# Expert low halves moved and cut into pieces, and unread TensorE products, in a decoder layer

### What does this kernel compute?

```python
x = x + attn(layernorm(x), Wq, Wk, Wv, Wo)             # 32 query heads, 8 key heads of 64, causal
x = x + xattn(layernorm(x), ctx, W_q, W_k, W_v, W_o)   # out = W_o (XQ - heads)
xf = layernorm(x)
scores = sigmoid(xf @ gate_w.T) + expert_bias          # 2 of 4 groups, then the 4 best experts
h = silu(xf @ w1[e]) * (xf @ w3[e])
y = sum over the token's experts of weight * (h @ w2[e])
z = (silu(xf @ sw1) * (xf @ sw3)) @ sw2
out = x + y + z
```

### Which lines change?

Unread products are added at the start (five, and one after each half of the transposes) and between the last steps of cross attention and the logits. In VectorE's program the low halves of expert 0 leave the place between the two shared ones; those of experts 0 and 1 are now made ahead of the wait for the lookup, those of 2, 3 and 4 where 1, 2 and 3 were, and those of 5 to 15 in quarters, one behind each operation of a block (three a block, four from block 12), where before four quarters of one expert stood at the end of each block.

```diff
         @block.tensor
         def _(pe):
+            def busy(n):
+                for _ in range(n):
+                    nc.tensor.matmul(ps_v[0][:], k_mem[0][:, 0:P], k_mem[0][:, 0:HALF], start=True, stop=True)
+
+            pe.wait_ge(s_zero, 1)
+            busy(5)
             pe.wait_ge(s_const, 32)
             for h in range(NHALF):
...
                     last.then_inc(s_tr, 1)
+                busy(1)
...
-            def weight_low(e, parts=1):
+            def weight_low(e, parts=1, some=None):
                 dve.wait_ge(com.s_whi, e + 1)
                 n = W_E // parts
-                for j in range(parts):
+                for j in some or range(parts):
...
-                last.then_inc(com.s_wlo, 1)
+                if j == parts - 1:
+                    last.then_inc(com.s_wlo, 1)
...
             shared_low(0)
-            weight_low(0)
             shared_low(1)
...
             z_tile(3)
+            weight_low(0)
+            weight_low(1)
 
             dve.wait_ge(s_inverse, 1)
...
             z_tile(5)
-            weight_low(1)
+            weight_low(2)
             z_tile(6)
-            weight_low(2)
+            weight_low(3)
             z_tile(7)
...
             z_added(NT - 1)
-            weight_low(3)
+            weight_low(DVE_FIRST)
             x_low(1)
+            pieces = iter((e, j) for e in range(DVE_FIRST + 1, E) for j in range(4))
+
+            def weight_piece():
+                for e, j in itertools.islice(pieces, 1):
+                    weight_low(e, 4, range(j, j + 1))
+
             for i in range(NB + 1):
                 if i < NB:
                     gated(i)
+                weight_piece()
                 if i >= 1:
                     h_low(i - 1)
+                weight_piece()
                 if i + 2 < NB:
                     x_low(i + 2)
-                if DVE_FIRST + i < E:
-                    weight_low(DVE_FIRST + i, 4)
+                weight_piece()
+                if i >= 12:
+                    weight_piece()
...
+            def busy(bank, n):
+                for _ in range(n):
+                    nc.tensor.matmul(bank[:], ident_b[:], mask[:].rearrange("p x n -> p (x n)"), start=True, stop=True)
...
             keys_values(*seven)
+            busy(ps_s[1], 3)
             cross_projected(*five)
+            busy(ps_s[1], 3)
             pe.wait_ge(x_res, NT - 2)
             queries(*seven)
             cross_scores(*seven)
+            busy(ps_s[1], 4)
             cross_probs_T(*six)
             cross_mixed(*six)
+            busy(ps_s[1], 2)
             cross_probs_T(*seven)
...
             cross_projected(*seven)
+            pe.wait_ge(x_diff, NT)
             tile_logits(0)
+            busy(ps_xo, 4)
             normed_T(1)
             normed_T(2)
+            busy(ps_xo, 4)
             tile_logits(1)
             logits_back(0)
+            busy(ps_xo, 3)
             tile_logits(2)
```

### What did one profiled run look like?

The page is one execution under the profiler, slowest core; times in us unless marked ns, Lnnn a source line. Parts: engine busy times, 40 slices in busy tenths (PEclk is TensorE's granted clock), DMA queues, the critical chain, the costliest instruction groups (busy, mean ns, idle before and its releaser), DMA issues.

```text
span 456.3 us, 8428 instructions
## 1 busy us (share of the span) xinstructions
PE 388.1 (85%) x2515; PEld 340.3 (75%) x2515; DVE 346.5 (76%) x772; ACT 195.6 (43%) x468; POOL 212.4 (47%) x204
## 2 busy tenths in 40 slices
PE   1999999879999999999996585796999999997900
PEld 0788887769989898989884355695888899986800
DVE  5799995987788898888967899967998654343337
ACT  2212233344546464654744352343974555444400
POOL 4199997233323231322402200027887777777520
PEclk9999999999999999999999988989999999999975
DMA  4342212756445252510108160008822333222276
GB/s 149 138 140 69 69 52 46 168 146 138 93 95 117 48 115 59 115 35 0 42 1 316 46 244 22 1 23 290 309 94 94 92 104 91 80 51 78 57 235 225
DMA packets 39715, 48.92 MB, mean 107 GB/s; under 512 B 22172, under 2 KB 30751, under 8 KB 39424
## 3 DMA queue, kind: packets, MB, share of 16 engines
q1 hardware_dynamic: 35168, 38.10, 28.8%
q0 software_dynamic: 4512, 10.37, 7.7%
HBM read 29.57 MB, written 8.26 MB: 83 GB/s over the span
## 4 chain that ended last, share of the span: by engine, by line
PE 46%; DVE 22%; issue 5%; DMA 4%; POOL 3%; ACT 1%; DVEq 0%; SPq 0%; POOLq 0%; ACTq 0%
PE ps_outT L1577 5%; PE ps_scores L1555 5%; PE ps_scores L128 3%; PE ps_scores L129 2%; PE ps_scores L130 2%; PE ps_y L128 2%; PE ps_y L129 2%; PE ps_x_scores L128 2%; PE ps_y L130 2%; DMA ranked_rows<-expert_rows 2%; PE ps_probsT L1565 2%; DVE probabilities L1197 2%; DVE row_max L1193 1%; PE ps_x_scores L129 1%; PE ps_x_scores L130 1%
## 5 line engine op out<-in xcount | busy, mean ns | idle before, releaser
L892 POOL TENSOR_TENSOR probabilities<-probabilities,row_inv 128x512 f32<-128x512 f32 x32 | 34.1, 1065 | 102.7 <-DVE row_inv L1205 102.7
L947 POOL DMA_INDIRECT expert_rows<-rows_out,row_target x47 | 50.1, 1066 | 17.9 <-issue 13.5
L969 ACT ACTIVATE probabilities<-probabilities 128x512 f32<-128x512 f32 x32 | 20.2, 631 | 62.2 <-DVE probabilities L1197 62.2
L128 PE MATMUL ps_y<-wo_hi,out_T_hi 128*128 128x256 f32 x128 | 40.2, 314 | 0.0
L129 PE MATMUL ps_y<-wo_lo,out_T_hi 128*128 128x256 f32 x128 | 36.0, 282 | 0.0
L130 PE MATMUL ps_y<-wo_hi,out_T_lo 128*128 128x256 f32 x128 | 36.0, 281 | 0.0
L1577 PE MATMUL ps_outT<-probs_T,v_blocks 128*128 128x256 f32 x128 | 33.8, 386 | 1.8 <-DVE out_T_lo L1174 1.8
L1555 PEld LDWEIGHTS ps_scores<-k_blocks,q_tile 128*128 128x128 f32 x256 | 33.9, 193 | 1.5
L1555 PE MATMUL ps_scores<-k_blocks,q_tile 128*128 128x128 f32 x256 | 33.7, 275 | 0.0
L1174 DVE TENSOR_TENSOR out_T_lo<-ps_outT,out_T_hi 128x512 fp32r<-128x512 f32 x32 | 22.0, 688 | 14.7 <-ACT out_T_hi L982 14.6
L1193 DVE TENSOR_REDUCE row_max<-ps_scores 128x8 f32<-128x512 f32 x32 | 21.9, 685 | 7.6 <-PE ps_scores L1555 7.3
(11 more groups left out here) (335 smaller groups left out, 1295.5 us busy)
## 6 DMA issues: line engine op xcount, KB each, us to landing
expert_raw<-in_experts SPq DMA_DIRECT2D x16, 608.0 KB, 7.1
q_tile<-q_rotated SPq DMA_DIRECT2D x64, 128.0 KB, 2.4
ranked_rows<-expert_rows SPq DMA_DIRECT2D x4, 1024.0 KB, 6.9
w_raw<-in_wqk SPq DMA_DIRECT2D x10, 256.0 KB, 2.7
wo_raw<-in_wo SPq DMA_DIRECT2D x2, 1024.0 KB, 5.1
k_blocks<-k_rotated SPq DMA_DIRECT2D x64, 32.0 KB, 1.9
v_blocks<-v SPq DMA_DIRECT2D x32, 64.0 KB, 2.2
x<-in_x SPq DMA_DIRECT2D x4, 256.0 KB, 3.5
```

What stands on the lines that cost most here:

```text
L128: pe.matmul(out, w[0][w_sl], x[0][x_sl], start=first, stop=False)
L892: nc.gpsimd.tensor_tensor(e, e, bc(ri[:, q % 4, :], 2, SEQ), ALU.mult).then_inc(s_norm, 1)
L947: nc.gpsimd.indirect_dma_start(out=rows, out_offset=bass.IndirectOffsetOnAxis(ap=dst_i[:, b:b + 1], axis=0), in_=yb[:, b % 3, :], in_offse ...
```

### How fast was the old version?

| | us |
|---|---|
| median of 3 runs | 461.3 (460.99 to 461.45) |
| the profiled execution's own time | 458.1 |
| its span | 456.3 |
| TensorE (PE) busy | 388.1 (85%) |
| VectorE (DVE) busy | 346.5 (76%) |
| GpSimd (POOL) busy | 212.4 (47%) |
| ScalarE (ACT) busy | 195.6 (43%) |

### Faster or slower?

Faster: a run takes 1.4% less time than it did.

The changed kernel took 454.62 us (median of 4 runs, 453.28 to 455.19) against 461.14 us (4 runs, 459.96 to 461.45): a ratio of 0.9863, 95% interval 0.9838 to 0.9888, or about 6.3 us less. The profiled execution after took 455.19 us with a span of 453.1 us. That of before (458.1 us) was shorter than every timed run of its kernel, so by their spans (456.3 and 453.1 us) the pair of traces shows only 3.2 of the 6.3 us; where it matters, traces of other kernels with the same code in a stretch are read beside it.

What follows compares the result with a forecast made beforehand. The prediction took GpSimd's back-to-back row transfers to set the end in the blocks, and TensorE's gapless work to carry the start's loss through. 1.8 + 0.6 + 2.4 = 4.8 us saved gave 456.5 us, range 453.5 to 459.8 us.

Steps and rivals of the forecast that it cites:

- the second and third term: VectorE's gains: 0.6 us ahead of the lookup and 2.4 us in the blocks.
- Start: TensorE's first projections: unread products in idle time bring the fast pace forward, about 2.0 us, of which 1.8 us counted.
- Ahead of the lookup: VectorE's queue before the routing: removing a low half could give 1.3 us; unread products delay logits 0.8 us; 0.6 counted.
- Blocks: GpSimd's issues up to 350 us: about 7 us excess; with pieces spread each waits for one at most; 2.4 us saved.
- the terms without the unread products: VectorE's changes alone: 1.3 us ahead of the routing, without the logits' delay, and 2.4 us in the blocks.
- the two low halves in the lookup's wait: VectorE's later wait of 2.86 us: two low halves fit in nearly exactly; no gain of their own was counted.
- The way to a loss: Blocks and start: more issues meet pieces, a 2 us loss, and unread products overrun into the transposes; 463 us, slower 0.08.

### Why was the prediction right, and where a step missed?

The main cause of the 6.3 us: in the blocks GpSimd issues the row transfers back to back and sets the end, and VectorE's runs of operations with two SBUF operands held some of its issues up. Cutting the runs into single quarters took that away: the first forty issues add up to 43.2 us, 47.0 before. With VectorE's low halves moved and the runs left whole the time stayed (460.73 against 460.52 us); moved and cut, it fell by 4.3 us (456.43 against 460.8 us). That it is this and not lighter work for VectorE is shown by a kernel whose runs were as long (1.58 us for 1.62 us) but were maxima that read one operand, the low halves being left out: its time fell to 455.49 from 460.52 us with every run left in place. The second cause is the start, where unread products bring TensorE's first projections to full pace: alone 458.9 against 460.8 us. The two add up: 4.3 and about 1.8 us, against 6.3 us for the whole change.

The forecast was 456.5 us (453.5 to 459.8), 4.8 us less by three terms; 454.62 us came, 6.3 us less. The start measured what was forecast for it; VectorE's part, the second and third term, measured 4.3 us for 3.0.

- **Start, forecast 1.8 us.** Right: the unread products at the start alone measured about 1.8 us (interval 0.9 to 2.8). The projections went from one every 0.43 us to one every 0.23 us, and the last output projection comes 1.2 us earlier in the mean of the traces. The Trainium skill, in "TensorE: Matmul & The Clock Gate", section "Part 1: The HAM clock gate", says that TensorE stands at half its clock by default and that activity releases it. The trace agrees with its two spacings, 0.43 us before, where TensorE came out of ten idle microseconds, and 0.23 us after 6.25 us of unread products.
- **Ahead of the lookup, forecast 0.6 us**: a low half of 1.42 us out of VectorE's queue, less what the unread products cost. The stretch from VectorE's last normalised low half to the routing did shrink, from 4.54 to 3.69 us. What those products cost in it isn't shown: without them one trace has 3.21 us and another 3.65 us. And in the time the term can't be found by itself: the low halves moved, with the runs left whole, left 460.73 against 460.52 us, and that trace lost 0.8 us again in a lookup that ran at half pace (granted clock 0.50 from 296 to 298 us). Leaving out the products between cross attention and the logits changed nothing that can be measured (0.9871 for 0.9863).
- **Blocks, forecast 2.4 us.** The mechanism was right in the main, as the kernel with the one-operand runs shows. Read too broadly was that an issue which starts inside a run takes 2.13 us: in the trace of before ten issues began with two or more operations of a run still to end, and four of them took 2.05 to 2.22 us, the others 1.00 to 1.24 us. The size was right against the profiled execution of before (120.4 to 118.0 us from the first gather to the 88th issue: the 88 issues got 3.7 us shorter in sum, and 1.4 us of it came back as waits), but that execution was a light case: two other traces with the runs of four took 121.8 and 121.5 us, so 2.4 to 3.8 us. VectorE's part alone measured 4.3 us (interval 2.7 to 5.9), where the terms without the unread products made 1.3 + 2.4 = 3.7 us.
- **The step that missed: the two low halves in the lookup's wait were counted as merely fitting in, and VectorE's two terms as adding up.** They don't. Moving the low halves alone gave nothing and cutting the runs alone cost 3.6 us (464.5 against 460.8 us), while both together gave 4.3 us. Three quarters a block feed three quarters of an expert while TensorE can use a whole one; with four experts made ahead, TensorE waited up to 1.99 us a block for a low half, in five blocks. The fifth expert ready ahead of the blocks, which the filled wait pays for, is what makes the spreading affordable.
- **The way to a loss** that was named, issues meeting more quarters because they are spread over more blocks, did not come. After the first fifteen issues twelve began inside a low half, ten before, but one of them took over 1.4 us, three before. The loss that was possible was another, that of the point above.

The Trainium skill, in "SBUF — State Buffer", section "SBUF: two separate sides", calls the port pair that VectorE and GpSimd share an exclusive lock: an operation of VectorE with two SBUF inputs holds it for the whole instruction against a GpSimd operation that reads SBUF. The trace agrees that such operations hold an issue up and others don't: one that began just behind the start of a single quarter took 1.30 us, one beside a run of one-operand maxima 1.00 us. Inside a run of four some took 2.05 to 2.22 us, longer than one operation of 0.47 us explains, and others 0.99 to 1.28 us.

Open is what decides which of the two happens inside a run, and whether it is the second operand or the wider write that counts (a maximum writes one column, a quarter 304). Open too is how the time before came to vary: 458.75 to 462.68 us over 17 runs. The half-pace stretches lie elsewhere in each trace (before, the granted clock was 0.50 in 262 to 264 us; with VectorE's low halves moved and cut and no unread products it was 0.50 in 242 to 244 us and 1.00 in 262 to 264 us), and the long issues fall differently; no run here separates the two.

### What carries over to other kernels?

Where GpSimd issues indirect transfers back to back, look at what VectorE does beside it: long unbroken runs of operations with two SBUF operands can lengthen the issues, and other work put between them takes most of it away. Before work is spread out, count its rate against its consumer's: a slower rate is paid from a lead, and the lead has to be built somewhere, best in another wait. Work for an idle TensorE pays where it ends before the real work starts and real work follows without a gap; in a stretch with many short waits it changed nothing here.

### What did the runs show of the hardware that was not expected?

- A run of four operations of VectorE without a gap (1.62 us) can hold an issue of GpSimd to the run's end, or let it through within one operation of 0.47 us. In three traces with such runs 31 issues began with two or more operations still to end: 14 took 2.05 to 2.22 us, 17 took 0.99 to 1.28 us, and none lay between. Beside the runs of one-operand maxima all 13 took 0.95 to 1.01 us.
- In the other direction no wait is seen: an issue that began at 333.14 us, before, just ahead of a run took 1.00 us, and the run its usual 1.62 us.
- At the start the profile's granted clock stands at 1.00 from 14 to 20 us while the products before the change follow each other at 0.43 us; there the spacing tells the pace, not that column.
- Twelve unread products in the stretch up to 254 us left the granted clock of 262 to 264 us, where the first logits run, at 0.50 (the lower of the two levels, 1.2 GHz). Without them it was 0.50 in three traces (before, the start's products alone, and the change without these products) and 1.00 in four.
